# Reciprocal-first quantisation scales, and the last chunk's hidden values in quarters, in a fused decoder layer

### Which function is being tuned?

```python
def _act_quant(x):
    scale = 127.0 / jnp.clip(jnp.max(jnp.abs(x), axis=-1, keepdims=True), 1e-05)
    xq = jnp.clip(jnp.round(x * scale), -128.0, 127.0) / scale
    return x + jax.lax.stop_gradient(xq - x)

def _bitlinear(x, w):
    return jnp.einsum('bsi,oi->bso', _act_quant(x), _weight_quant(w))

gate = jax.nn.silu(_bitlinear(x, w_gate))
up = _bitlinear(x, w_up)
return _bitlinear(gate * up, w_down)
```

### What was edited?

The quantisation scale of the feed-forward's input was 127 times rstd over the clamped product of maximum and rstd. It becomes the minimum of 127/Q_MIN times rstd and the reciprocal of the maximum over 127 (floored at a tiny constant); the clamped product is still computed, after the scale, for GpSimd's dequantisation factors. The hidden scale is changed alike: the reciprocal of the raw maximum, times 127, limited by a cap that GpSimd computes; the floor sits in a fifth column of the partial maxima. Both apply to all four chunks. In the last chunk, the hidden values are quantised, transposed, evicted and multiplied in quarters, in four PSUM banks: ScalarE quantises one and evicts two, VectorE quantises three and evicts two. Twelve warm matmuls stand before the last transposes in place of nineteen, and none between transposes and down projection in place of two.

```diff
+TINY = 1e-30
...
-        amh, amax, rmax, qh = (sb(n, [P, w]) for n, w in (("amh", UNITS), ("amax", 1), ("rmax", 1), ("qh", 1)))
+        amh, amax, rmax, qh = (sb(n, [P, w]) for n, w in (("amh", UNITS + 1), ("amax", 1), ("rmax", 1), ("qh", 1)))
+        hcap = pair(sb, "hcap", [P, 1])
...
+        def quarter(t, q):
+            return t[:, q * NK // QUARTERS:(q + 1) * NK // QUARTERS, 0:LAST.n]
+
+        def quarter_bank(q):
+
+            return (*ps_gu, ps_a, ps_rec[LAST.p])[q][:, 0:NK // QUARTERS * LAST.n]
+
+        def quarter_columns(q):
+            return slice(q * INNER // QUARTERS, (q + 1) * INNER // QUARTERS)
...
+            pool.memset(amh[:, UNITS:], TINY)
...
+                wait(pool, s_hsc, s.c + 1)
+                pool.tensor_scalar(hcap[p][0:n], hsc[p][0:n], 127.0 / Q_MIN, 1.0, ALU.mult, ALU.mult)\
+                    .then_inc(s_hcap, 1)
...
+            def quantise_quarter(q):
+                wait(act, s_qh, NCH)
+                wait(act, pe_hqT, HALVES * (NCH - 1))
+                w = quarter_columns(q)
+                act.activation(hqm[0:LAST.n, w], hid[0:LAST.n, w], ACT.Identity, scale=qh[0:LAST.n, 0:1],
+                               bias=magic16[0:LAST.n, 0:1]).then_inc(s_hq_last[q], 1)
+
+            def evac_quarter(q):
+                wait(act, pe_hqT_last[q], 1)
+                wait(act, pe_dn, NCH - 1)
+                act.activation(quarter(hqT, q), quarter_bank(q).rearrange("p (k n) -> p k n", k=NK // QUARTERS),
+                               ACT.Identity, bias=nmagic16[:, 0:1]).then_inc(s_hqT_last[q], 1)
...
-                (quantise_h, LAST, 0), (evac_hq, LAST, 0)])
+                (quantise_quarter, 0), (evac_quarter, 1), (evac_quarter, 2)])
...
-            def scales3(s):
+            def scale_max(s):
 
                 n, p = s.n, s.p
                 wait(dve, s_am3, s.c + 1)
+                dve.tensor_scalar(amd[p][0:n], am3[p][0:n], 1.0 / 127.0, TINY, ALU.mult, ALU.max).then_inc(s_amd, 1)
+
+            def invert_max(s):
+
+                wait(dve, s_amd, s.c + 1)
+                dve.reciprocal(ramc[s.p][0:s.n], amd[s.p][0:s.n]).then_inc(s_ramc, 1)
+
+            def scale_x(s):
+
+                n, p = s.n, s.p
+                wait(dve, s_ramc, s.c + 1)
                 wait(dve, s_rs[2], s.c + 1)
+                dve.scalar_tensor_tensor(out=qs[p][0:n], in0=rs[2][p][0:n], scalar=127.0 / Q_MIN, in1=ramc[p][0:n],
+                                         op0=ALU.mult, op1=ALU.min).then_inc(s_qs, 1)
+
+            def clamped_max(s):
+
+                n, p = s.n, s.p
                 dve.tensor_scalar(amc[p][0:n], am3[p][0:n], rs[2][p][0:n, 0:1], Q_MIN, ALU.mult, ALU.max)\
                     .then_inc(s_amc, 1)
-                wait(dve, s_amc, s.c + 1)
-                dve.reciprocal(ramc[p][0:n], amc[p][0:n]).then_inc(s_ramc, 1)
-                wait(dve, s_ramc, s.c + 1)
-                dve.scalar_tensor_tensor(out=qs[p][0:n], in0=ramc[p][0:n], scalar=127.0, in1=rs[2][p][0:n],
-                                         op0=ALU.mult, op1=ALU.mult).then_inc(s_qs, 1)
...
             def hidden_scales(s):
                 n = s.n
                 wait(dve, s_amax, s.c + 1)
-                wait(dve, s_hsc, s.c + 1)
+                dve.reciprocal(rmax[0:n], amax[0:n]).then_inc(s_rmax, 1)
+                wait(dve, s_rmax, s.c + 1)
+                wait(dve, s_hcap, s.c + 1)
+                for q in range(HALVES):
+                    wait(dve, s_hq[q], s.c)
+                dve.scalar_tensor_tensor(out=qh[0:n], in0=rmax[0:n], scalar=127.0, in1=hcap[s.p][0:n],
+                                         op0=ALU.mult, op1=ALU.min).then_inc(s_qh, 1)
+
+            def hidden_clamped(s):
+                n = s.n
                 dve.tensor_scalar(hmax[s.p][0:n], amax[0:n], hsc[s.p][0:n, 0:1], Q_MIN, ALU.mult, ALU.max)\
                     .then_inc(s_hmax, 1)
-                wait(dve, s_hmax, s.c + 1)
-                dve.reciprocal(rmax[0:n], hmax[s.p][0:n]).then_inc(s_rmax, 1)
-                wait(dve, s_rmax, s.c + 1)
-                for q in range(HALVES):
-                    wait(dve, s_hq[q], s.c)
-                dve.scalar_tensor_tensor(out=qh[0:n], in0=rmax[0:n], scalar=127.0, in1=hsc[s.p][0:n],
-                                         op0=ALU.mult, op1=ALU.mult).then_inc(s_qh, 1)
...
-                (2, residual2), (3, stats3), (7, absmax3), (8, scales3),
+                (2, residual2), (3, stats3), (7, absmax3), (7, scale_max), (8, invert_max), (8, scale_x), (8, clamped_max),
...
-                (28, hidden, 3), (29, hidden_max, 3), (30, hidden_scales), (47, residual3),
+                (28, hidden, 3), (29, hidden_max, 3), (30, hidden_scales), (30, hidden_clamped), (47, residual3),
...
-                (residual2, LAST), (stats3, LAST), (centre3, dve, LAST), (absmax3, LAST), (scales3, LAST),
-                (quantise_x, LAST), (hidden_last, LAST, 0), (hidden_last, LAST, 1), (hidden_max, LAST, 0),
+                (residual2, LAST), (stats3, LAST), (centre3, dve, LAST), (absmax3, LAST), (scale_max, LAST), (invert_max, LAST),
+                (scale_x, LAST), (quantise_x, LAST), (clamped_max, LAST), (hidden_last, LAST, 0),
+                (hidden_last, LAST, 1), (hidden_max, LAST, 0),
                 (hidden_last, LAST, 2), (hidden_max, LAST, 1), (hidden_last, LAST, 3), (hidden_max, LAST, 2),
-                (hidden_max, LAST, 3),
-                (hidden_scales, LAST), (quantise_h1, LAST), (evac_hq1, LAST), (residual3, LAST)])
+                (hidden_max, LAST, 3), (hidden_scales, LAST), (quantise_quarter, 1), (quantise_quarter, 2),
+                (quantise_quarter, 3), (hidden_clamped, LAST), (evac_quarter, 0), (evac_quarter, 3),
+                (residual3, LAST)])
...
+            def quarter_T(q):
+                pe.wait_ge(s_hq_last[q], 1)
+                for k in range(NK // QUARTERS):
+                    c = q * NK // QUARTERS + k
+                    last = pe.matmul(quarter_bank(q)[:, k * LAST.n:(k + 1) * LAST.n], hqm[0:LAST.n, c * P:(c + 1) * P],
+                                     ident16[0:LAST.n, 0:LAST.n], start=True, stop=True)
+                last.then_inc(pe_hqT_last[q], 1)
+
+            def quarter_down(q, first, final):
+                if first:
+                    pe.wait_ge(s_h, UNITS * NCH)
+                pe.wait_ge(s_hqT_last[q], 1)
+                for k in range(q * NK // QUARTERS, (q + 1) * NK // QUARTERS):
+                    last = pe.matmul(ps_x[0:LAST.n, 0:D], hqT[:, k, 0:LAST.n], w_q[:, 2, k * D:(k + 1) * D],
+                                     start=(first and k % 2 == 0), stop=(final and k % 2 == 1))
+                if final:
+                    last.then_inc(pe_dn, 1)
...
-                (keep_warm, 19 * WARM_N, ps_rec[0]), (hidden_T, LAST, 0), (hidden_T, LAST, 1), (keep_warm, 2 * WARM_N, ps_rec[0]),
-                (down, LAST, 0), (down, LAST, 1)])
+                (keep_warm, 12 * WARM_N, ps_rec[0]), (quarter_T, 1), (quarter_T, 0), (quarter_T, 2), (quarter_T, 3),
+                (quarter_down, 1, True, False), (quarter_down, 0, False, False), (quarter_down, 2, False, False),
+                (quarter_down, 3, False, True)])
```

More of the change, by code:

```diff
@@ L229, in decoder_layer @@
         xqm, xqT = pair(sb, "xqm", [P, D], F16), pair(sb, "xqT", [P, H, P], BF16)
-        am3, amc, ramc, qs, sgh, hsc = (pair(sb, n, [P, 1]) for n in ("am3", "amc", "ramc", "qs", "sgh", "hsc"))
+        am3, amd, amc, ramc, qs, sgh, hsc = (
+            pair(sb, n, [P, 1]) for n in ("am3", "amd", "amc", "ramc", "qs", "sgh", "hsc"))
         th = pair(sb, "th", [P, UW])
@@ L250, in decoder_layer @@
         s_sgh, s_hsc, s_dq = sems("s_sgh", "s_hsc", "s_dq")
+        s_amd, s_hcap = sems("s_amd", "s_hcap")
         s_ab, s_prep, s_ahi, s_alo = sems("s_ab", "s_prep", "s_ahi", "s_alo")
@@ L282, in decoder_layer @@
         s_hq, s_hqT = ([sem(f"{n}{q}") for q in range(HALVES)] for n in ("s_hq", "s_hqT"))
+        QUARTERS = 4
+        s_hq_last, s_hqT_last, pe_hqT_last = ([sem(f"{n}{q}") for q in range(QUARTERS)]
+                                              for n in ("s_hq_last", "s_hqT_last", "pe_hqT_last"))
         REC_PARTS = [0, 1, 4, 7, 8]
@@ L1008, in residual3, with quantise_quarter, evac_quarter @@
                                          in1=x3[s.p][0:s.n], op0=ALU.mult, op1=ALU.add).then_inc(s_out, 1)
[L1010 to L1025, removed]
+            def quantise_quarter(q):
+                wait(dve, s_qh, NCH)
+                wait(dve, pe_hqT, HALVES * (NCH - 1))
+                w = quarter_columns(q)
+                dve.tensor_scalar(hqm[0:LAST.n, w], hid[0:LAST.n, w], qh[0:LAST.n, 0:1], MAGIC16, ALU.mult, ALU.add)\
+                    .then_inc(s_hq_last[q], 1)
+            def evac_quarter(q):
+                wait(dve, pe_hqT_last[q], 1)
+                wait(dve, pe_dn, NCH - 1)
+                dve.tensor_scalar(quarter(hqT, q), quarter_bank(q).rearrange("p (k n) -> p k n", k=NK // QUARTERS),
```

(9 more changed lines are left out.)

### What does the profiler show before the change?

How to read it: one execution, slowest core, us unless ns; L and a number is a source line. 1 busy time by engine, 2 the same in 40 slices (tenths; PEclk the granted TensorE clock), 3 DMA queues, 4 the chain that set the end, 5 groups by cost and what they waited for, 6 DMA issues and landing times.

```text
span 172.5 us, 5742 instructions; the slowest of 8 cores (170.4 to 172.5 us)
## 1 busy us (share of the span) xinstructions
PE 156.4 (91%) x2278; PEld 122.4 (71%) x2278; DVE 125.2 (73%) x525; ACT 82.0 (48%) x293; POOL 54.3 (31%) x131
## 2 busy tenths in 40 slices
PE   0398967999999998999999999999999999999793
PEld 0297736678688978887999898669976666566441
DVE  4637865789888588999987898796756377846462
ACT  2506902577277677754344753323263333165420
POOL 4152520521445649743172843030213000002100
PEclk9999999999999999999999999999999999999999
DMA  4999960000000000000000000000000000000000
GB/s 61 271 304 342 344 232 4 2 4 0 6 0 4 6 0 4 0 6 0 4 6 0 4 0 4 30 4 0 6 4 2 4 30 4 0 4 32 4 0 30
DMA packets 3339, 7.59 MB, mean 44 GB/s; under 512 B 496, under 2 KB 1648, under 8 KB 2928
## 3 DMA queue, kind: packets, MB, share of 16 engines
q1 hardware_dynamic: 3312, 7.22, 13.8%
HBM read 6.69 MB, written 0.52 MB: 42 GB/s over the span
## 4 chain that ended last, share of the span: by engine, by line
PE 74%; DVE 12%; ACT 5%; issue 3%; DMA 3%; POOL 1%; SPq 0%; DVEq 0%; ACTq 0%
PE ps_rec L1073 21%; PE ps_rec L1094 14%; PE ps_a L1136 10%; PE ps_rec L1099 9%; PE ps_x L1112 4%; PE ps_rec L1186 4%; DMA wk<-in_wk 3%; PE ps_gu L1228 3%; PE ps_x L1250 2%; PE ps_f L1118 2%; DVE gs_hi L724 2%; PE ps_f L1136 2%; PE ps_x L1118 1%; DVE st L841 1%; DVE qseg L877 1%
## 5 line engine op out<-in xcount | busy, mean ns | idle before, releaser
L1073 PE MATMUL ps_rec<-warm 128*128 128x512 f16 (+2 forms) x246 | 67.1, 347 | 0.0
L547 ACT ACTIVATE ps_ring<-ps_rec 128x8 f32<-128x8 f32 x127 | 20.6, 162 | 61.0 <-PE ps_rec L1099 57.5
L1094 PEld LDWEIGHTS ps_rec<-gs_hi,a_hi 128*128 128x128 f16 x508 | 31.7, 96 | 19.7 <-DVE gs_hi L724 15.9
L1094 PE MATMUL ps_rec<-gs_hi,a_hi 128*128 128x4 f16 x508 | 42.8, 169 | 1.6 <-DVE gs_hi L724 1.3
L1094 PE MATMUL ps_rec<-gs_hi,a_lo 128*128 128x4 f16 x508 | 41.3, 167 | 0.0
L724 DVE SCALAR_TENSOR_TENSOR gs_hi<-tau,ps_ring 128x8 f16<-128x8 f32 x127 | 21.3, 168 | 21.1 <-ACT ps_ring L547 19.5
L1094 PEld LDWEIGHTS ps_rec<-gs_hi,a_lo 128*128 128x128 f16 x508 | 32.8, 97 | 0.1
L1099 PE MATMUL ps_rec<-gs_lo,a_hi 128*128 128x4 f16 x508 | 32.7, 169 | 0.0
L728 DVE TENSOR_TENSOR_SCAN gs_lo<-ps_ring,gs_hi 128x24 f16<-128x24 f32 x127 | 26.2, 207 | 4.3
L1073 PEld LDWEIGHTS ps_rec<-warm 128*128 128x128 f16 x246 | 21.1, 96 | 8.4
L1099 PEld LDWEIGHTS ps_rec<-gs_lo,a_hi 128*128 128x128 f16 x508 | 21.2, 96 | 0.0
(11 more groups left out here) (174 smaller groups left out, 271.9 us busy)
## 6 DMA issues: line engine op xcount, KB each, us to landing
w_in<-in_gate SPq DMA_DIRECT2D x1, 1024.0 KB, 10.1
w_in<-in_up SPq DMA_DIRECT2D x1, 1024.0 KB, 12.8
w_in<-in_down SPq DMA_DIRECT2D x1, 1024.0 KB, 15.5
xin<-in_x SPq DMA_DIRECT2D x4, 128.0 KB, 10.1
cin<-in_ctx SPq DMA_DIRECT2D x1, 512.0 KB, 6.6
out<-ot SPq DMA_DIRECT2D x4, 128.0 KB, 1.7
wk<-in_wk SPq DMA_DIRECT2D x1, 256.0 KB, 4.8
wv<-in_wv SPq DMA_DIRECT2D x1, 256.0 KB, 5.0
```

What stands on the lines that cost most here:

```text
L547: act.activation(state, halves(ps_rec[s.p], s)[:, :, k * B:(k + 1) * B], ACT.Tanh, scale=1.0 / PRE_SCALE).then_inc(s_state, 1)
L1073: pe.matmul(spare[:, 0:w], warm[:, 0:P], warm[:, 0:w], start=not add, stop=True, skip_group_check=add)
L1094: pe.matmul(out(m), w[:, k2, m * P:(m + 1) * P], gs_hi[q][:, :, k2, 2], start=False, stop=False, skip_group_check=True)
```

### What were the times without the change?

| what | value |
|---|---|
| time, median of 3 runs (range) | 174.4 us (173.66 to 174.51) |
| time of the profiled execution | 174.29 us |
| span of its slowest core | 172.5 us (the eight cores: 170.4 to 172.5) |
| granted TensorE clock, mean | 1.000 (0.999 on one core) |
| busy: TensorE, VectorE, ScalarE, GpSimd | 91%, 73%, 48%, 31% |
| last step's tanh to the end of the span | 155.86 to 172.5 us |

### What did the forecast say?

The prediction took the serial recurrence, and behind it the last chunk's feed-forward, to bound the kernel. Tail savings of 0.3, 0.25 and 1.1 gave about 1.65 us, less 0.4 for earlier chunks: 1.25 us less, 173.1 us, range 172.4 to 174.0.

### Did it help?

New time over old: 0.9917, so faster.

The changed kernel takes 172.56 us (median of 5 runs, 172.45 to 172.79), the kernel before 174.17 us in the 5 runs compared with it. The ratio is 0.9917, 95% interval 0.9899 to 0.9935: 1.45 us less by the ratio (1.1 to 1.8; the two medians differ by 1.61). The profiled execution took 172.56 us, its slowest core's span is 170.7 us, and the granted clock's mean lies between 0.996 and 1.000 on the eight cores.

A forecast was written before the change was run, and what follows sets the result against it.

The forecast's parts named there:

- The scale of the feed-forward's input no longer waits for rstd: Last chunk's tail, first term: a reciprocal not waiting for GpSimd's rstd puts xqm, quantising the input, about 0.3 us earlier.
- The product ahead of the hidden scale leaves the chain: Last chunk's tail, second term: the product at 165.78, 0.21 us and a handover, leaves the chain; about 0.25 us saved.
- The quarters: Last chunk's tail, third term: hidden scale to end of down projection takes 2.2 us instead of 3.3, 1.1 saved.
- only two matmuls behind the last of them: Part of the quarters' 2.2 us: only two down-projection matmuls follow the last eviction, where eight took 1.05 in a row.
- The warm matmuls had to go: Last chunk's tail: the seven warm matmuls removed must go, or they would fill the time gained.
- The charge of 0.4 us for the added scalars in the three earlier chunks: Recurrence steps, three earlier chunks: scaled maximum makes its step up to 0.3 us late, the following lighter; 0.4 us charged.
- 1.65 us from the tail: Last chunk's feed-forward: total saving forecast from the terms of 0.3, 0.25 and 1.1 us.
- The way to slower that was named: Added scalars delay recurrence steps 0.5 us per chunk, quarters save only 0.3 beside scales' 0.55: 175.1 us; slower, chance 0.07.

### Why was the prediction right, and where its terms were off?

The forecast was 173.1 us, 1.25 us less than the kernel before; measured were 172.56 us and 1.45 us less. The cause of the gain is the last chunk's feed-forward, a chain with nothing else to hide it: from the last recurrence step's tanh to the last output operation it fell from 13.90 to 12.37 us on the slowest core, and by 1.52 or 1.53 us on every other, while the recurrence ahead of it took 124.42 us before and 124.43 after. Counted on that stretch, the new scales alone (halves, all the warm matmuls) save 0.37 us, the scales with fewer warm matmuls 0.74, the quarters with fewer warm matmuls and the old scales 0.91, and all together 1.53.

- **The scale of the feed-forward's input no longer waits for rstd (the norm's reciprocal standard deviation): 0.3 us forecast, 0.35 measured.** The reciprocal of the maximum now runs while GpSimd computes rstd, and one minimum is left behind it.
- **The product ahead of the hidden scale leaves the chain: 0.25 us forecast, 0.26 measured.** Together with the first point this is 0.61 us, but the kernel with only these two and all nineteen warm matmuls gained 0.37: the second saving was spent in TensorE's queue.
- **The quarters: 1.1 us forecast, 0.92 measured between quantising the hidden values and the last output.** The step that was mis-sized is "only two matmuls behind the last of them", that is, behind the last eviction. The down projection's eight matmuls ran as one block of 1.05 us, 0.13 us each. The last eviction ended 1.74 us after the hidden scale was used; two matmuls behind it, with a handover of 0.15, would have ended at about 2.15, near the 2.2 forecast (an estimate from these rows). But the block starts as soon as the first quarter is evicted, at 1.20 (the last transposes end at the same time, 1.22), and a handover of 0.15 and 1.05 us of matmuls behind that make 2.40: the end is set by that point and all eight matmuls. With halves and the same twelve warm matmuls, transposes started 0.87 us after the hidden scale was used, down projection 1.27 us after that, output 1.07 us after that; with quarters it is 0.41, 0.94 and 1.07. So the gain is in starting transposes and evictions earlier, none in a shorter end.
- **The warm matmuls had to go: right.** With nineteen of them put back into the changed kernel, the stretch grew by 0.84 us. Taking them away was not the gain by itself: with halves, going from nineteen warm matmuls before the transposes and two behind them to twelve and none was worth 0.37 us. Quarters with nineteen saved only 0.32 us over halves with nineteen, with twelve 0.79. Both together are worth more than the sum of each, because the transposes start when the later of the two is done, the warm matmuls or the quantising.
- **The charge of 0.4 us for the added scalars in the three earlier chunks was too high.** It assumed that the scaled maximum makes its recurrence step up to 0.3 us late in each chunk and that the following step regains a part. In the second chunk this happened: the step ran 0.19 us longer and the following one 0.08 shorter, 0.12 us over three steps. In the third chunk VectorE was done with the maximum before the next step needed it; no step ran late, and the three took 0.07 us less, the following one 0.95 us where it had been 1.04. The fourth chunk did not change. The whole loop took 124.42 us before and 124.43 after. That the forecast came so near is partly luck: 1.65 us from the tail less 0.4 for the earlier chunks was forecast, and 1.53 less about nothing came, so a tail sized too large by 0.12 us and a charge sized too large by 0.4 partly cancel.

The way to slower that was named, 0.5 us of delay in each of the three chunks and only 0.3 us from the quarters, showed neither condition. What was not run: fewer warm matmuls with old scales and halves. By the trace of the kernel before, its first half was quantised at 167.24 and its transposes started at 167.43, so not more than about 0.15 us was to be had there; that is an estimate. Nor do the runs separate the finer cut from the order of the pieces: with halves TensorE waits first for ScalarE's half, quantised in 0.81 us, with quarters first for a quarter of VectorE's. VectorE's half of 512 took 0.48 us, so halves transposed in the other order could have started about 0.33 us earlier (an estimate), and that much of the quarters' 0.79 us may be owed to the order.

The Trainium skill, "VectorE: DVE Perf Modes", section "The TRN2 errata", says that VectorE and ScalarE operations that read the on-chip memory SBUF are slower than specified by a fixed cost per instruction, and advises tiles of at least 512 elements. A cost per instruction is seen here: ScalarE quantises 512 elements in 0.81 us and 256 in 0.60, so two quarters on it would take more than a half. The advice would forbid the quarters, and here the measurement decides: each operation got dearer per element and the chain got shorter, since the next engine starts on the first piece, and VectorE, with three pieces in 0.88 us, took a quarter over from the slower ScalarE. How much is owed to each of these two was not measured.

### What carries over to other kernels?

A stage with nothing to hide behind is paid link by link: what shortens it is to let operations start on inputs that are ready early (a reciprocal of the raw maximum, ahead of a slow rstd), and to let the next engine start on the first piece of a stage that is cut finer, even at a dearer price per element. When pricing such a cut, ask which piece the last stage waits for: here it ran as one block behind the first piece, not as a short rest behind the last. After such a gain, look at what else the waiting engine has been given to do: filler that was sized for the old wait becomes the new wait, and here seven filler matmuls too many would have taken 0.84 of 1.53 us back. A small operation added to a loop cost nothing here where the engine had room before the loop's next operation, and where it had none (one step 0.19 us longer) the lighter step behind it gave a part back, so count the iterations around it, not one.

### What did the runs show of the hardware?

Fewer warm matmuls did not lower TensorE's clock while it had matmuls left. Three stretches of the changed kernel, on core 5, whose mean clock was the lowest. Columns: stretch and its length in us; busy us and number of instructions of TensorE's matmuls, TensorE's weight loads, VectorE, ScalarE and GpSimd; granted clock, DMA share, GB/s:

```profile
163.00:166.00 3.00, 2.38 (x16) 0.96 (x14) 2.86 (x13) 1.21 (x3) 0.25 (x1) 1.00 0.00 0
166.00:168.20 2.20, 1.03 (x8) 0.69 (x8) 0.87 (x3) 0.23 (x1) 0.02 (x1) 1.00 0.00 0
168.20:170.70 2.50, 0.00 (x0) 0.00 (x0) 0.00 (x0) 0.00 (x0) 0.00 (x0) 0.57 0.15 52
```

The clock stands at its full 2.4 GHz level through the transposes and the down projection, as on the other seven cores (1.00 in the first two stretches), and is lower (0.57 on average) only in the last stretch, in which TensorE has nothing left to do: all that is behind it is the store. Five of the eight cores show a lower mean there, 0.57 to 0.92, and three stay at 1.00. The Trainium skill, "TensorE: Matmul & The Clock Gate", section "What's actually happening", says that the low level is the default and that activity releases it; the trace agrees in so far as the clock fell only after TensorE had stopped, and the fall cost nothing here.

The warm matmuls themselves are regular: nineteen of 512 columns held TensorE's queue for 4.10 us in the kernel before and in both kernels with nineteen, 0.216 us each, so seven are 1.51 us. The Trainium skill, "TensorE: Matmul & The Clock Gate", section "Wait — 56ns, not 53.3ns?", gives 215.7 ns from start to start for 512 columns at full clock, which the trace bears out.
